# Causal attention loop: heads in halves of 64 rows, masks in float32r pieces, weighings parted

### Which function is being tuned?

```python
x = x + 0.5 * _L0_ffn_ref(_layernorm(x), ...)
x = x + _L0_attn_ref(_layernorm(x), W_attn, b_attn, W_proj, b_proj)
x = x + 0.5 * _L0_ffn_ref(_layernorm(x), ...)
# _L0_attn_ref: T = 2048, H = 16 heads, D = 8
qkv = x @ W_attn + b_attn
q, k, v = jnp.split(qkv, 3, axis=-1)          # each split into heads
q = apply_p_rope(q, positions, D); k = apply_p_rope(k, positions, D)
attn = jnp.einsum('bhqd,bhkd->bhqk', q, k) / scale
attn = jnp.where(causal_mask, attn, jnp.finfo(attn.dtype).min)
attn = jax.nn.softmax(attn, axis=-1)
y = jnp.einsum('bhqk,bhkd->bhqd', attn, v)
return y @ W_proj + b_proj
```

### What does the change do?

The operands of maxima and scores are cut to the 64 rows in which the head's pair of slots lies (`side`), so that `qmT`, `qT` and `own` need two variants instead of four. The order of heads in the maxima becomes 0, 2, 1, 3, which alternates the halves, and the two scores of a pair (now of one head in each half) begin with the half that the last max unit didn't use. A causal mask was one bfloat16 matmul with the identity; it is now two float32r matmuls of 64 rows. The weighings of two key tiles stood together and are parted. Idle transposes are added ahead of turns, and the take-out of a group's sum on VectorE moves to a later gap.

```diff
-PARTS_OF = [(j, h, part) for part in GO for j in range(OWN) for h in range(HG)]
+HEADS_BY_SIDE = (0, 2, 1, 3)
+PARTS_OF = [(j, h, part) for part in GO for j in range(OWN) for h in HEADS_BY_SIDE]
...
-JOB_UNITS = {"q": 8, "acc": 4}
+JOB_UNITS = {"q": 6, "acc": 4}
...
-        qmT = sb("qmT", [P, NG, HG, QW], F32R)
-        qT = sb("qT", [P, 2, HG, QW], F32R)
-        own = sb("own", [P, HG])
+        qmT = sb("qmT", [P, NG, 2, QW], F32R)
+        qT = sb("qT", [P, 2, 2, QW], F32R)
+        own = sb("own", [P, 2])
...
-        cmf = sb("cmf", [P, 2, P])
-        cmask = sb("cmask", [P, 2, P], BF16)
+        cmf = sb("cmf", [P, 3, 2, P])
+        cmask = sb("cmask", [P, 3, 2, P], F32R)
...
-                    if q == 2 and n >= 1 and at == 0:
+                    if q == GAPS - 1 and n >= 1 and at == 0:
                         take_out(n - 1)
...
-                    for h in range(HG):
-                        copied = nc.scalar.activation(qmT[:, which, h], src[:, 0:QW], ACT.Identity, scale=own[:, h:h + 1])
+                    for v in range(2):
+                        copied = nc.scalar.activation(qmT[:, which, v], src[:, 0:QW], ACT.Identity, scale=own[:, v:v + 1])
...
+                keep_warm(nc, K, ps[:, 6 + t % 2, 0:P], warm)      # turn_next: 3 in the prologue
...
+                    keep_warm(nc, K, ps[:, MISC, 0:P], 4)          # turn_queries for n > 0, and turn_acc
...
+            def add_mask(out, side, z, half):
+                cols = (slice(P // 2 * half, P), slice(0, P // 2 * (half + 1)))[z]
+                return nc.tensor.matmul(out[:, cols], cmask[side, 2, half, :], cmask[side, z, half, cols],
+                                        start=False, stop=half == 1, skip_group_check=True)
...
-                mm = nc.tensor.matmul(out[:, 0:width], qmT[:, n, h, P * j:P * (j + 1)],
-                                      kT[:, n, 512 * part:512 * part + width], start=True, stop=not last,
+                side = slice(P // 2 * (h // 2), P // 2 * (h // 2 + 1))
+                mm = nc.tensor.matmul(out[:, 0:width], qmT[side, n, h % 2, P * j:P * (j + 1)],
+                                      kT[side, n, 512 * part:512 * part + width], start=True, stop=not last,
                                       skip_group_check=True)
                 if last:
-                    mm = nc.tensor.matmul(out[:, width - P:width], K.identb[:, :], cmask[:, 0, :],
-                                          start=False, stop=True, skip_group_check=True)
+                    for half in range(2):
+                        mm = add_mask(out[:, width - P:width], side, 0, half)
...
-                for a in range(2):
-                    out = ps[:, 2 * SCORE_ROOM[unit] + a, :]
-                    mm = nc.tensor.matmul(out[:, off:QW], kT[:, n, P * kt:P * (kt + 1)], qT[:, n % 2, 2 * pair + a, off:],
-                                          start=True, stop=True, skip_group_check=True)
-                    if kt >= OWN0:
-                        mm = nc.tensor.matmul(out[:, off:off + P], K.identb[:, :], cmask[:, 1, :],
-                                              start=False, stop=True, skip_group_check=True)
+                sides = (done % 2, 1 - done % 2)
+                for a in sides:
+                    side = slice(P // 2 * a, P // 2 * (a + 1))
+                    mm = nc.tensor.matmul(ps[:, 2 * SCORE_ROOM[unit] + a, off:QW], kT[side, n, P * kt:P * (kt + 1)],
+                                          qT[side, n % 2, pair, off:], start=True, stop=True, skip_group_check=True)
+                for half in range(2 if kt >= OWN0 else 0):
+                    for a in sides:
+                        mm = add_mask(ps[:, 2 * SCORE_ROOM[unit] + a, off:off + P],
+                                      slice(P // 2 * a, P // 2 * (a + 1)), 1, half)
...
                 if 1 <= d <= LAST_MAX_PAIR:
                     weigh(*KEY_STEPS[2 * d - 2])
-                    weigh(*KEY_STEPS[2 * d - 1])
...
                 for unit in lots[4]:
                     max_unit(unit)
-                score_pair(n, 2 * at + 1, 1)
+                if 1 <= d <= LAST_MAX_PAIR:
+                    weigh(*KEY_STEPS[2 * d - 1])
+                score_pair(n, 2 * at + 1, 1, lots[4].stop)
```

More of the change, by code:

```diff
@@ L1788, in _ @@
             sp.dma_start(r2c[:, :, :], dram["rope2_c"]).then_inc(S["c_in"], 16)
-            sp.dma_start(cmf[:, :, :], dram["causal_mask"]).then_inc(S["c_in"], 16)
+            sp.dma_start(cmf[:, :, :, :], dram["mask_halves"]).then_inc(S["c_in"], 16)
             sp.dma_start(wproj[:, :], dram["W_proj"]).then_inc(S["c_in"], 16)
@@ L1942, in _ @@
             sine(1)
-            nc.vector.tensor_copy(cmask[:, :, :], cmf[:, :, :]).then_inc(S["c_bias"], 1)
+            nc.vector.tensor_copy(cmask[:, :, :, :], cmf[:, :, :, :]).then_inc(S["c_bias"], 1)
             biased(2)
@@ L2027, in _, with out_q @@
                 out_turned(t)
-            def out_q(n, heads):
+            def out_q(n, some):
                 past(act, S["c_st"], 2 * KEY_BASE[n - 1] if n else 0)
                 act.wait_ge(S["c_q_tp"], n + 1)
-                for h in heads:
-                    nc.scalar.activation(qT[:, n % 2, h], ps[:, MISC, 0:QW], ACT.Identity,
-                                         scale=own[:, h:h + 1]).then_inc(S["c_q"], 1)
+                for v in some:
+                    nc.scalar.activation(qT[:, n % 2, v], ps[:, MISC, 0:QW], ACT.Identity,
+                                         scale=own[:, v:v + 1]).then_inc(S["c_q"], 1)
             def exps(n, kt, pair):
@@ L2054, in _ @@
             K.bring_table(nc, ACT.Exp)
-            out_q(0, range(HG))
+            out_q(0, range(2))
             for s, (n, kt) in enumerate(KEY_STEPS):
@@ L2059, in _ @@
                     job = JOB_AT[s // 2]
-                    if job and job[0] == "q":
-                        out_q(job[1], (2 * (s % 2) + pair,))
+                    if job and job[0] == "q" and s % 2 == 0:
+                        out_q(job[1], (pair,))
             K.bring_table(nc, ACT.Sqrt)
@@ L2068, in group, with turn_next @@
                 return ap[:, t, HG * g:HG * (g + 1)].rearrange("p h s -> p (h s)")
-            def turn_next(t):
+            def turn_next(t, warm=0):
                 kind, k, which = TURNS[t]
                 past(pe, S["c_turned"], t - 1)
+                keep_warm(nc, K, ps[:, 6 + t % 2, 0:P], warm)
                 if kind == "y":
@@ L2127, in wait_free @@
                 else:
-                    pe.wait_ge(S["c_q"], HG * (m + 1))
+                    pe.wait_ge(S["c_q"], 2 * (m + 1))
             def turn_queries(n):
                 wait_free(JOB_BEFORE[("q", n)])
+                if n:
+                    keep_warm(nc, K, ps[:, MISC, 0:P], 4)
                 pe.wait_ge(S["c_mrow"], n + 1)
@@ L2145, in max_unit, with score_pair @@
                 out = ps[:, MAX_BANK[unit], :]
-                mm = nc.tensor.matmul(out[:, 0:width], qmT[:, n, h, P * j:P * (j + 1)],
-                                      kT[:, n, 512 * part:512 * part + width], start=True, stop=not last,
+                side = slice(P // 2 * (h // 2), P // 2 * (h // 2 + 1))
+                mm = nc.tensor.matmul(out[:, 0:width], qmT[side, n, h % 2, P * j:P * (j + 1)],
+                                      kT[side, n, 512 * part:512 * part + width], start=True, stop=not last,
                                       skip_group_check=True)
                 if last:
-                    mm = nc.tensor.matmul(out[:, width - P:width], K.identb[:, :], cmask[:, 0, :],
-                                          start=False, stop=True, skip_group_check=True)
+                    for half in range(2):
+                        mm = add_mask(out[:, width - P:width], side, 0, half)
                 mm.then_inc(S["c_mx"], 1)
-            def score_pair(n, kt, pair):
+            def score_pair(n, kt, pair, done):
                 unit = 2 * (KEY_BASE[n] + kt) + pair
@@ L2162, in score_pair @@
                 if kt == 0:
-                    pe.wait_ge(S["c_q"], HG * n + 2 * pair + 2)
+                    pe.wait_ge(S["c_q"], 2 * n + pair + 1)
                 if SCORE_ROOM[unit] == 2:
                     pe.wait_ge(S["c_max"], MAX_BASE[NG])
-                for a in range(2):
-                    out = ps[:, 2 * SCORE_ROOM[unit] + a, :]
-                    mm = nc.tensor.matmul(out[:, off:QW], kT[:, n, P * kt:P * (kt + 1)], qT[:, n % 2, 2 * pair + a, off:],
-                                          start=True, stop=True, skip_group_check=True)
-                    if kt >= OWN0:
-                        mm = nc.tensor.matmul(out[:, off:off + P], K.identb[:, :], cmask[:, 1, :],
-                                              start=False, stop=True, skip_group_check=True)
+                sides = (done % 2, 1 - done % 2)
[7 more added lines that the diff above has]
+                                      slice(P // 2 * a, P // 2 * (a + 1)), 1, half)
                 mm.then_inc(S["c_st"], 1)
```

(17 more changed lines are left out.)

### What does the profiler show before the change?

One profiled execution on the slowest core, in us unless ns is written; L12 is line 12 of the kernel. 1 busy time (PEld: TensorE's weight loads), 2 busy tenths in 40 slices (PEclk: granted clock), 3 DMA queues, 4 the chain that ended last, 5 costly groups with the idle time before them and its releaser, 6 DMA issues. The chain is left out here.

```text
span 707.9 us, 15870 instructions; the slowest of 8 cores (698.2 to 707.9 us)
## 1 busy us (share of the span) xinstructions
PE 658.7 (93%) x5841; PEld 455.7 (64%) x5841; DVE 495.2 (70%) x1119; ACT 478.7 (68%) x1280; POOL 217.2 (31%) x160
## 2 busy tenths in 40 slices
PE   4898999999989989998999989999999898999997
PEld 1435888877544478887767866556656555676575
DVE  3897788775559868886677799887777302943843
ACT  1978988885468889997833475666666784653652
POOL 0897355221619514442134432000000000610600
PEclk9999999999999999999999999999999999888887
DMA  5702333334010043332100500000000000221210
GB/s 134 212 0 61 92 92 92 91 107 138 0 31 0 1 119 92 91 91 62 32 1 1 169 8 0 1 1 1 1 1 1 1 1 1 61 85 34 67 31 11
DMA packets 27308, 35.72 MB, mean 50 GB/s; under 512 B 8456, under 2 KB 15840, under 8 KB 26592
## 3 DMA queue, kind: packets, MB, share of 16 engines
q1 hardware_dynamic: 27232, 34.71, 17.4%
HBM read 14.58 MB, written 0.20 MB: 21 GB/s over the span
## 5 line engine op out<-in xcount | busy, mean ns | idle before, releaser
L1924 DVE TENSOR_REDUCE c_mparts<-c_ps 128x1 f32<-128x512 f32 (+2 forms) x192 | 115.0, 650 | 22.9 <-PE c_ps L2146 14.9
L2045 ACT ACTIVATE c_ks<-c_ps 128x768 f32<-128x768 f32 (+2 forms) x128 | 94.2, 772 | 47.9 <-PE c_ps L2168 38.9
L1113 ACT ACTIVATE sS<-ps,mx 128x128 f32<-128x128 f32 x304 | 107.2, 381 | 20.1 <-DVE mx L753 19.9
L566 POOL TENSOR_TENSOR ta<-qk,rc 128x1024 f32<-128x1024 f32 x32 | 75.6, 2362 | 109.0 <-DVE tb L403 92.4
L753 DVE TENSOR_REDUCE mx<-ps 128x4 f32<-128x512 f32 x76 | 49.1, 685 | 46.5 <-PE ps L1317 46.5
L1242 PE MATMUL ps<-wqkv,sS 128*128 128x512 f32 x152 | 74.9, 621 | 3.6 <-DMA qks<-in_k_scale 2.1
L2146 PE MATMUL c_ps<-c_kT,c_qmT 128*128 128x512 f32 (+2 forms) x192 | 76.2, 428 | 1.9 <-ACT c_kT L1985 0.7
L2168 PE MATMUL c_ps<-c_qT,c_kT 128*128 128x384 f32 (+2 forms) x256 | 68.9, 358 | 4.0 <-ACT c_ks L2045 2.0
L1113 ACT ACTIVATION_READ_ACCUMULATOR sS<-ps,mx 128x1 f32 x304 | 66.8, 220 | 0.0
L2168 PEld LDWEIGHTS c_ps<-c_qT,c_kT 128*128 128x128 f32 x256 | 45.1, 190 | 20.7 <-ACT c_ks L2045 16.6
L1242 PEld LDWEIGHTS ps<-wqkv,sS 128*128 128x128 f32 x152 | 27.5, 195 | 41.6 <-issue 38.1
(11 more groups left out here) (206 smaller groups left out, 1507.7 us busy)
## 6 DMA issues: line engine op xcount, KB each, us to landing
vs<-v SPq DMA_DIRECT2D x38, 256.0 KB, 2.4
ve<-v SPq DMA_DIRECT2D x76, 128.0 KB, 2.4
wqkv<-in_wqkv SPq DMA_DIRECT2D x4, 768.0 KB, 5.4
rc<-in_rope_cc SPq DMA_DIRECT2D x2, 1024.0 KB, 10.7
rs<-in_rope_s SPq DMA_DIRECT2D x2, 1024.0 KB, 13.1
w<-in_w SPq DMA_DIRECT2D x4, 341.0 KB
x_tok<-in_x SPq DMA_DIRECT2D x4, 256.0 KB, 7.5
ta<-in_local_mask SPq DMA_DIRECT2D x1, 1024.0 KB, 6.7
```

What stands on the lines that cost most here:

```text
L566: nc.gpsimd.tensor_tensor(by_head(ta[:, i % 2]), by_head(qk[:, i]), rc[:, i].rearrange("p z a d -> p z (a d)").rearrange("p z (o d) -> p z ...
L1113: nc.scalar.activation(prob[:, slot(i), s, :], ps[:, score_bank(i, z), j * P:(j + 1) * P], ACT.Exp, bias=mx[:, p, s:s + 1], accum_out=rsum ...
L1924: nc.vector.tensor_reduce(mparts[:, n % 2, HG * j + h, part:part + 1], ps[:, MAX_BANK[unit], 0:width], AX_X, ALU.max).then_inc(S["c_max"], 1)
L2045: nc.scalar.activation(pr[:, step % 4, 2 * pair:2 * pair + 2, off:], ps[:, room:room + 2, off:QW], ACT.Exp, scale=float(D2) ** -0.5).then_ ...
```

### What were the times without the change?

| what | us |
|---|---|
| median of 3 runs | 713.1 (712.49 to 714.72) |
| the profiled execution | 709.71 |
| its span, slowest core | 707.9 |
| spans of the other cores | 698.2 to 707.6 |
| TensorE busy | 658.7 (93%) |
| VectorE busy | 495.2 (70%) |
| ScalarE busy | 478.7 (68%) |

### What was predicted before the run?

TensorE was taken to bound the causal loop, VectorE after the change. Loop minus 14, tail minus 3, prologue minus 0 to 1, costs plus 2: about minus 15, from 713 to 698 us; range 688 to 712, 8 chances in 10.

### What happened to the run time?

The kernel now needs 1.2% less time.

The changed kernel takes 704.71 us (median of 4 runs, 702.19 to 705.99) against 713.32 us: ratio 0.9882, 95% interval 0.9845 to 0.9918, so 8.6 us or 1.2% faster. 698 was forecast.

A forecast was written before the change was run, and what follows sets the result against it.

The forecast's parts named there:

- The mechanism: Maxima and scores: matmuls in one row half run beside the other's; parted weighings cut the block from 1.50 to 0.75 us.
- The term that was mis-sized: Loop with maxima, 450 to 553 us: VectorE becomes the bound, 17 us of 103 may go, 3 kept: minus 14.
- the 95% of the prologue: VectorE's busy share there (38.23 of 40 us), applied to the loop: 81.5 us of work takes 86 us.
- The three us set aside for late scores and masks: Loop with maxima: late scores and masks keep perhaps 3 of the 17 us that may go.
- The prologue: Stretch before the loop, already bound by VectorE: minus 0 to 1 us, though ScalarE's masked copies halve.
- 2 us in all for masks, their load and idle transposes: Costs against the gain: twice the mask matmuls, in float32r, the larger mask load and the idle transposes: plus 2 us.
- The tail: After the last maxima, to 589 us: 29.1 us of ScalarE's work at 90% is 32 us: minus 3.
- a way to the other side: Halves don't overlap and added mask matmuls load TensorE, or its clock falls as it idles: about 720 us; slower 0.08.

The follow-up runs named there:

- early take-out: Changed kernel with weighings together only in each group's first pair, so VectorE takes the group's sum out at its old gap: 702.66 us against 710.61, ratio 0.9916.
- weighings together: Changed kernel with a pair's two weighings together again and the take-out at its old gap; halves, masks, idle transposes stay: 707.89 us against 710.61, ratio 0.9977.
- free bank: On top of the early take-out, no maximum goes to the shared bank in the four gaps ahead of a sum's transposes: 699.34 us against 705.69, ratio 0.9914.

### Why was the prediction right in its direction and 7 us too low?

**The mechanism was right.** It was that matmuls in different row halves run beside each other, that this makes room on TensorE, and that VectorE, fed by parted weighings, becomes the bound. Two maxima of 512 columns take 0.49 us in alternating halves, 0.73 us in the same half and 0.71 us on full rows. In an ordinary stretch (500 to 510 us, core 1) VectorE is then busy 9.63 of 10 us; it waits for maxima 0.4 us in all, 2.0 before, and the weight loads of maxima wait for VectorE 2.2 us, 1.2 before. TensorE counts 10.00 of the 10 us, with ends that are modelled, so that it has little room either. An ordinary pair of key tiles takes 3.86 instead of 4.77 us. This is the main cause of the gain of 1.2%: over the 18 pairs of the loop without a turn (TensorE's transposes of the next group's queries or of the last group's sum) it makes 12.6 us. Both parts are needed. The halves without the parting bring the ordinary pair to 4.32 us, and the parting without the halves leaves it at 4.79; that whole schedule on full rows made the kernel 1.5% slower.

On this the Trainium skill, "TensorEngine Tiling (Array Packing)", section "Key Properties", says that different tiles of the array can load weights and multiply in parallel; the 0.49 against 0.73 us agree. Its section "Performance Considerations" warns that tiling speeds up TensorE but not the emptying of PSUM; the 9.63 of 10 us of VectorE agree.

**The term that was mis-sized is the loop's.** It was put at minus 14 us, by 81.5 us of VectorE's work at the 95% of the prologue. It measured minus 8 us (110.1 to 102.2), and VectorE was busy 84% of it. The step that failed is to take this share from the prologue, where the maxima have six banks to themselves, and to apply it to a loop where they have three, one of them shared with the turns. In an ordinary pair it held: VectorE idles 0.18 of 3.86 us. The three us set aside for late scores and masks didn't cover this. In the four pairs of the loop that hold a turn the kernel lost 4.3 us. There TensorE does transposes through a bank that the maxima use too, in order, and VectorE runs dry behind it: in the changed kernel TensorE idles 1.03 us ahead of the transposes of a sum, and VectorE then 1.50 us. Before the change the bank came free just in time, and only the weight load waited 0.16 us. Two things differ now, and no run parts them: VectorE has become the bound, and the change lets the maxima back into the bank sooner after a turn of the queries (`JOB_UNITS`), which puts the last of them right ahead of the sum's transposes. The second alone makes an estimated 0.6 of the 1.03 us, one reduction (528.92 to 529.52). Three costs were measured by runs:

- the idle transposes: without them the four pairs are 1.7 us shorter (0.42 to 0.45 each);
- the late take-out of a group's sum on VectorE, which came with the parted weighings: put back early, with the weighings together in the first pair of each group, it gains 0.66 us in the pair with the turn of the sum and loses 0.39 in the pair before it, 0.5 us for two turns;
- the shared bank: with no maximum in it ahead of the turn of a sum, on top of the early take-out, the pair with that turn falls from 6.29 to 5.19 us and the pair before it grows by 0.59, which is 1.0 us for two turns.

They make about 3.3 of the 4.3 us; they were measured in different kernels, so that their sum is an estimate. The rest stays open, and so does why the pairs right behind the turns of a sum gained only 0.2 us.

**The prologue** was expected to stay within a us, with 2 us in all for masks, their load and idle transposes. It grew by 2.7 us. With the idle transposes and the old masks and full rows it takes 34.5 us, with the new masks and no idle transposes 34.4, against 33.0 before: 1.5 and 1.4 us, about half each. The forecast took it for VectorE's stretch, but TensorE is the busier there now (38.20 of 40 us, VectorE 36.14), so that added TensorE work lengthens it. The first maximum also starts about 0.9 us later (mean of the cores, 410.5 to 411.4 us); the cores of one run lie over 3 us apart in this, and its cause wasn't tried.

**The tail** was put at minus 3 us and measured minus 3.9 (37.5 to 33.6). The forecast's own figures give minus 4: 36 us before, and 29.1 us of ScalarE's work at 90%, 32 us. The 90% wasn't reached: ScalarE is busy 28.21 of 33 us, 85%.

**The clock** stood in the forecast only as a way to the other side. It took a smaller part. In the changed kernel's profile the granted clock fell to 0.5 inside the loop on three of eight cores, in the kernel before's on none. On two of the three it stayed there for 13.7 us, and their loop took 107.0 us instead of 102.2; on the third for 3.4 us, and its loop took 103.7. Core 5 of the changed kernel, then core 1 in the same stretch:

```profile
485.00:490.00 5.00, 4.34 (x30) 1.65 (x28) 4.70 (x9) 3.02 (x4) 0.00 (x0) 0.87 0.02 5
490.00:500.00 10.00, 8.80 (x41) 4.07 (x37) 4.52 (x9) 3.07 (x4) 0.00 (x0) 0.50 0.00 0
```

```profile
485.00:490.00 5.00, 4.35 (x36) 2.12 (x33) 4.73 (x10) 3.02 (x4) 0.00 (x0) 1.00 0.02 5
490.00:500.00 10.00, 8.37 (x67) 3.79 (x64) 7.57 (x15) 6.05 (x8) 0.00 (x0) 1.00 0.00 0
```

Both cores did the same work ahead of it; a clock of 0.5 is the 1.2 GHz level, and core 5 did 41 matmuls in 10 us where core 1 did 67. The slowest core of that execution, 704.1 us, carries this; core 1, without it, took 699.1.

By stages on a core at full clock the sum is 0.9 + 2.7 - 7.9 - 3.9, or minus 8.2 us, beside 8.6 measured. That they lie so near is partly chance: the kernel's time is that of the slowest core of each execution, and the clock's share in it differs from one to the next, in both kernels.

### What carries over to other kernels?

Two halves of an array's rows gave room only to the engine that owned the bound; give the next engine its feed in the same step, as here the parted weighings did, or half of the gain in an ordinary pair is missing. When the bound moves, look at the rare parts of the loop before the common one: a shared bank that came free just in time can become a wait when its last user stands one gap later or when the engine that frees it becomes the late one. Read stage lengths on cores with an undisturbed clock: they agreed within 0.1 us and told apart changes that the kernel's time, with intervals of 0.3 to 0.7% to either side, could not.

### What did the runs show of the hardware?

The alternation of the halves mattered where two maxima stand together: with the heads in order, neighbours in the same half, the prologue took 3.7 us longer and the loop only 0.8 us. In the loop scores in both halves stand between most maxima.

The last stage, from the last weighing to the end, takes 108.7 us on a core whose granted clock is 1.00 and 117.4 us on one that has 0.81 for 102 us of it, in the kernel before (cores 2 and 1) as in the changed one (108.8 on core 6, 117.4 on core 1). So this clock, which came in both kernels, moves a core's span as much as the change does. The Trainium skill, "TensorE: Matmul & The Clock Gate", section "Seeing it yourself", says that a peak-current limit takes a whole die to 13/16 of the clock once three of its cores run dense matmuls. The level agrees, 0.81; that it takes the whole die doesn't: in the kernel before's profile cores 0 and 1 had it and cores 2 and 3 of the same die kept 1.00, and here the measurement decides.

A fall to 0.5 came on some cores and not on others that did the same work up to that point. In one profile each it came inside the loop on no core in the two kernels on full rows, and in those with halves on three of eight cores (the changed kernel), one (early take-out), one (no idle transposes), four (heads in order), five (weighings together) and seven (free bank). What chooses the core wasn't found.
